# Attention layer with a quantised feed-forward: orders and waits of five places in an eight-core kernel

### What is the reference?

```python
xn = layernorm(x)
# local attention: window of K = 17 keys, 16 heads of 64
q = ln(silu(xn @ Wq)); k = ln(silu(xn @ Wkv[:, :C])); v = silu(xn @ Wkv[:, C:])
width, sharp = ...                      # from silu(xn @ Wwin + bwin)
soft_mask = sigmoid((width - rel) * sharp)
attn = softmax(scores - (1 - soft_mask) * 1e4)
a = silu((sum of attn[w] * v[l + w - 8]) @ Wout)
# feed-forward: h on a grid of 1/256, GELU interpolated between 33 points
h = round256(xn @ w1 + b1); h = round256(pwl_gelu(h))
f = round256(h @ w2 + b2)
out = x + a + f
```

### Which lines change?

Five places, and three moves of buffers that they need:

- The wait for the value stores goes from the end of stage A to the head of stage B, into SP alone. So that no buffer of stage B lies where a store may still be reading, two of the three mask tiles `dm` and the softmax sums move in SBUF.
- POOL clears the padded softmax tiles `pn` one by one after the mask work of tiles 1 and 2, not both ahead of it, and DVE waits for each at its first use, not for both at the start.
- On ACT the tanh of the output of tile it - 3 comes ahead of the exponential of tile it.
- In stage C `ix` waits until `hm` of three steps before is done (the last reader of its buffer), not until `yq` of that step is.
- The first group's four banks are evicted at step 35, not 37; and the w1 groups are issued in the order 4, 3, 5, 6, 7 at steps 0, 4, 6, 8, 10, not 4, 5, 3, 6, 7 at steps 0, 1, 4, 6, 8.

```diff
-        dm = [at("dm%d" % i, WORK + (40320, 30720, 33792)[i], [128, 768], F32) for i in range(3)]
+        dm = [at("dm%d" % i, WORK + (40320, 36864, 29696)[i], [128, 768], F32) for i in range(3)]
...
-                sync.wait_ge(v_st[0], 16 * 10)
-                sync.wait_ge(v_st[1], 16 * 8)
...
         with nc.Block() as blk:
             @blk.sync
             def _(sync):
+                sync.wait_ge(v_st[0], 16 * 10)
+                sync.wait_ge(v_st[1], 16 * 8)
...
-                for i in range(2):
-                    gp.memset(pn[i][:], 0.0).then_inc(c_pad, 1)
                 for n in range(1, NT + 3):
                     if n < NT:
                         mask_arg(gp, n)
+                    if n <= 2:
+                        gp.memset(pn[n - 1][:], 0.0).then_inc(c_pad, 1)
...
-                v.wait_ge(c_pad, 2)
...
                         vraw.join(v)
+                        if m < 2:
+                            v.wait_ge(c_pad, m + 1)
                         if m >= 2:
                             v.wait_ge(c_ptr, m - 1)
...
                         mask(a, it + 1)
+                    if it >= 3:
+                        out_tanh(a, it - 3)
                     n = it
                     if 0 <= n < NT:
                         a.wait_ge(c_sh, n + 1)
                         a.activation(lg[n % 3][:], lg[n % 3][:], AF.Exp).then_inc(c_exp, 1)
-                    if it >= 3:
-                        out_tanh(a, it - 3)
...
-                    if st >= 37 and (st - 37) % 16 == 0:
-                        grp = (st - 37) // 16
+                    if st == 35 or st > 37 and (st - 37) % 16 == 0:
+                        grp = (st - 35) // 16
...
                         if g >= 3:
-                            a.wait_ge(f_yq, g - 2)
+                            a.wait_ge(f_hm, g - 2)
                         a.activation(ix[g % 3][:], ps1(g), AF.Identity, bias=b1i[:, g % FC:g % FC + 1], scale=1.0
...
-                    if st in (0, 1, 4, 6, 8):
-                        w1_load(gp, {0: 4, 1: 5, 4: 3, 6: 6, 8: 7}[st])
+                    if st in (0, 4, 6, 8, 10):
+                        w1_load(gp, {0: 4, 4: 3, 6: 5, 8: 6, 10: 7}[st])
```

More of the change, by code:

```diff
@@ L698, in build_nc @@
         pt = [at("pt%d" % i, WORK + 25600 + 2048 * i, [128, 1024], BF16) for i in range(2)]
-        nmx = [at("nmx%d" % i, WORK + 29696 + 64 * i, [128, H], F32) for i in range(2)]
-        sme = [at("sme%d" % i, WORK + 29824 + 64 * i, [128, H], F32) for i in range(2)]
-        rsm = [at("rsm%d" % i, WORK + 29952 + 64 * i, [128, H], F32) for i in range(2)]
+        nmx = [at("nmx%d" % i, WORK + 43392 + 64 * i, [128, H], F32) for i in range(2)]
+        sme = [at("sme%d" % i, WORK + 43520 + 64 * i, [128, H], F32) for i in range(2)]
+        rsm = [at("rsm%d" % i, WORK + 43648 + 64 * i, [128, H], F32) for i in range(2)]
         def ptr(n):
```

### What did one profiled run look like?

The page is one execution under the profiler, slowest core; times in us unless marked ns, Lnnn a source line. Parts: engine busy times, 40 slices in busy tenths (PEclk is TensorE's granted clock), DMA queues, the critical chain, the costliest instruction groups (busy, mean ns, idle before and its releaser), DMA issues.

```text
span 887.2 us, 17296 instructions; the slowest of 8 cores (867.5 to 887.2 us)
## 1 busy us (share of the span) xinstructions
PE 762.8 (86%) x5729; PEld 366.9 (41%) x5808; DVE 680.6 (77%) x822; ACT 584.8 (66%) x805; POOL 365.8 (41%) x248
## 2 busy tenths in 40 slices
PE   0797899996962878789689969999999999999998
PEld 0343454443531444454234324444444444444443
DVE  2466989996855778874968997997979979777752
ACT  1468998895973555556768766766757667586720
POOL 1021433231535667645645543544535435344310
PEclk9998999997985989999979989999999999999999
DMA  8992564552492989566972105325244252342583
GB/s 175 197 168 59 72 119 96 99 96 36 80 142 62 195 200 229 186 222 183 178 124 80 48 30 128 116 84 164 74 120 130 76 163 84 106 133 73 154 277 138
DMA packets 75383, 113.05 MB, mean 127 GB/s; under 512 B 7296, under 2 KB 54400, under 8 KB 75040
## 3 DMA queue, kind: packets, MB, share of 16 engines
q1 hardware_dynamic: 58816, 84.53, 30.9%
q0 software_dynamic: 14032, 25.23, 21.5%
q10 hardware_dynamic: 2448, 2.19, 0.8%
HBM read 116.15 MB, written 29.39 MB: 164 GB/s over the span
## 4 chain that ended last, share of the span: by engine, by line
PE 22%; DVE 20%; issue 7%; DMA 3%; DVEq 1%; ACT 1%; SPq 0%; ACTq 0%
DVE ghi L997 13%; PE PB L951 7%; PE PA L951 7%; DVE yq L1001 5%; PE PT L308 5%; PE PA L308 4%; DMA xe<-res 2%; DMA out<-xe 2%; DVE hm L1039 1%; PE PA L324 1%; DVE yo L1030 0%; ACT ix L1060 0%; DVEq L44 0%; DVEq L996 0%; DVEq L995 0%
## 5 line engine op out<-in xcount | busy, mean ns | idle before, releaser
L1099 POOL TENSOR_TENSOR ghi<-ghi,glo 128x512 f32<-128x512 f32 x128 | 192.7, 1506 | 239.2 <-ACT ghi L1078 239.2
L997 DVE SCALAR_TENSOR_TENSOR ghi<-hm,ghi 128x512 f32<-128x512 int32 x128 | 171.3, 1338 | 0.1
L427 POOL TENSOR_TENSOR sv<-sv,bmean 128x1024 f32<-128x1024 f32 (+1 forms) x33 | 62.7, 1915 | 176.8 <-DVE bvar L480 176.8
L308 PE MATMUL PA<-xnT,w1t 128*128 128x512 bf16 x504 | 121.4, 383 | 7.8 <-DVE hm L1039 7.2
L308 PE MATMUL PT<-xnT,w1t 128*128 128x512 bf16 x499 | 120.7, 382 | 2.6 <-PEq L706 1.9
L1060 ACT ACTIVATE ix<-PT,b1i 128x512 bf16<-128x512 f32 x64 | 43.9, 686 | 75.0 <-DVE yq L1001 57.4
L1001 DVE SCALAR_TENSOR_TENSOR yq<-glo,ghi 128x512 int32<-128x512 f32 x128 | 92.4, 722 | 0.2
L1075 ACT ACTIVATE glo<-ix,cg 128x512 f32<-128x512 bf16 x128 | 90.9, 710 | 0.3
L1078 ACT ACTIVATE ghi<-ix,cg 128x512 f32<-128x512 bf16 x128 | 90.8, 710 | 0.0
L951 PE MATMUL PA<-w2t,hidA 128*128 128x512 bf16 x250 | 75.5, 386 | 14.3 <-ACT hidA L1072 8.1
L308 PEld LDWEIGHTS PA<-xnT,w1t 128*128 128x128 bf16 x512 | 50.2, 98 | 68.4 <-issue 9.3
(11 more groups left out here) (117 smaller groups left out, 1260.9 us busy)
## 6 DMA issues: line engine op xcount, KB each, us to landing
w2t<-w2b SPq DMA_DIRECT2D x110, 256.0 KB, 3.0
xr<-xm SPq DMA_DIRECT2D x16, 512.0 KB, 9.2
w2b<-w POOLq DMA_DIRECT2D x16, 512.0 KB, 8.2
xa<-xm SPq DMA_DIRECT2D x16, 512.0 KB, 5.7
w1t<-w POOLq DMA_DIRECT2D x8, 1024.0 KB, 20.4
res<-att SPq DMA_DIRECT2D x16, 512.0 KB, 5.3
vw<-v_s SPq DMA_DIRECT2D x32, 192.0 KB, 4.4
xe<-res SPq DMA_DIRECT2D x24, 256.0 KB, 3.9
```

Source lines behind the costliest of these rows:

```text
L308: ins = pe.matmul(ps1(g), w1t[:, (i // 4) * 4096 + kc * 512 + (i % 4) * 128:(i // 4) * 4096 + kc * 512 + (i % 4 + 1) * 128], xnT[:, kc * T ...
L427: gp.tensor_tensor(s, s, m.unsqueeze(2).broadcast_to([np_, H, D]), ALU.subtract).then_inc(p_c, 1)
L997: vraw.step(v.scalar_tensor_tensor(ghi[g % 3][:], hm[g % 3][:], 4.0, ghi[g % 3][:], ALU.mult, ALU.mult))
L1099: gp.tensor_tensor(ghi[g % 3][:], ghi[g % 3][:], glo[g % 3][:], ALU.subtract).then_inc(f_dg, 1)
```

### How fast was the old version?

| what | value |
|---|---|
| time, median of 3 | 895.51 us |
| profiled execution: time, span of its slowest core | 888.76 us, 887.2 us |
| spans of the eight cores | 867.5 to 887.2 us |
| busy share of the span: PE, DVE, ACT, POOL | 86%, 77%, 66%, 41% |
| 262 to 285 us (A to B): PE busy, granted clock | 3.10 us of 23.00, 0.57 |
| 285 to 390 us (B): PE and DVE busy | 82.39 and 85.03 us of 105.00 |
| 415 to 526 us (C, first part): PE and DVE busy | 91.20 and 97.42 us of 111.00 |
| 526 to 753 us (C, middle): PE and DVE busy | 223.19 and 199.90 us of 227.00 |
| starts of two `ghi` on DVE, one step apart | 507.31 and 510.45 us |

### Faster or slower?

Run time went down by 3.4%.

The changed kernel takes 865.88 us (median of 5 runs), against 891.03 us for the kernel before on the same chip; the ratio is 0.9661, 95% interval 0.9622 to 0.9700, so it is faster by 27 to 34 us. (Two of the five runs had one die at a lower clock and are not in the ratio.) The profiled execution took 857.66 us; its cores span 842.1 to 856.1 us, against 867.5 to 887.2 us before.

A forecast was written before the change was run, and what follows sets the result against it. Bound by a barrier between the first stages, mostly DVE in attention, DVE's 3.14 us steps in the early feed-forward, then PE from about 526 us. 895.5 - 7 - 6 - 5 - 5 = 872.5 us; 873 likeliest, range 860 to 886.

The forecast's parts named there:

- The boundary: Between stages A and B: DVE starts near 265.6 us instead of 272.65, gaining 7 us, all on the path.
- The tanh ahead of the exponential: In attention: DVE's 22.5 us wait for the output tanh mostly goes; counted at 6 us.
- The first eviction two steps earlier: In the feed-forward: PE's 5.1 us wait goes, as the banks are full two steps earlier; 5 us.
- The index pass that starts earlier: In the feed-forward: GELU passes and POOL come 0.6 us earlier, DVE's step 2.85 us; 5 us with smaller eviction waits.
- The order of the weight groups: In the feed-forward's first part: weight groups and PE bind part of DVE's shorter step; no gain of its own.
- Smaller waits at later evictions: In the feed-forward: smaller waits at later evictions, counted together with the index pass at 5 us.
- The way to the other side that was feared: In the feed-forward: POOL's subtraction stalls every `yq`, about 3.4 us per step, about 906 us; slower by over 0.5%: 0.05.

### Why was the prediction right in the whole and off in its parts?

The forecast was 873 us, a gain of 22.5; measured were 865.88 us and a ratio of 0.9661, some 30 us. That the sum came near is in part luck: the tanh and the first eviction were counted at 11 us and gave about 2, while the index pass and the order of the weights gave far more than the 5 counted. The main cause of the outcome is the first part of the feed-forward, which became 18.8 us shorter up to its second eviction (171.05 to 152.26, median of eight cores): DVE's step fell there from 3.14 us to 2.28, as its slope is no longer held by POOL's subtraction (0.68 us in place of 1.75), and PE no longer stands for a late weight group. Two lines share it: the index pass that no longer waits for `yq`, and the fourth weight group that no longer stands behind the fifth. With the index wait alone put back this stretch was 11.5 us longer, with the weight order alone put back 9.5 us, with the eviction alone put back 0.4 us; the parts do not simply add, as with the new index wait alone in the kernel before the stretch was 9.1 us shorter. These are landmarks of one execution each; the whole times of these runs are too scattered to tell the parts.

- **The boundary, 7 us: right.** With the store wait left to SP alone and the clears behind the mask work, the time from PE's first scores to DVE's first sum went from 8.33 to 1.32 us, and no later stretch grew by it. The two moves were not run apart.
- **The tanh ahead of the exponential, 6 us: wrong.** DVE's wait for the tanh did fall, from a median of 26.2 to 16.5 us, but the step that failed was that this time would come off the stage: from its first to its sixteenth sum the stage gave 0.9 us, and with the order alone put back it was 1.5 us longer. DVE's idle time fell by 8.0 us and its busy time rose by 8.3 for the same operations, since its shift (`lg<-lg,nmx`, ahead of the exponential), and at times the multiplication behind it, now more often met POOL's addition of the residual and was held by it (51 of 120 shifts, 22 before, 26 with the order put back).
- **The first eviction two steps earlier, 5 us: wrong in cause.** PE's wait of 5.1 us was real and is gone, but it goes as well with the eviction left at step 37, where PE waits 0.26 us. DVE evicted late because its steps were long. That the banks are full two steps earlier, as assumed, no longer holds with short steps: DVE waits 2.76 us for PE there.
- **The index pass that starts earlier, 5 us: right in mechanism, too small.** DVE's slope (`ghi<-hm,ghi`) did leave the shadow of POOL's subtraction of the two GELU values, but DVE's step was put at 2.85 us and came to 2.28, the pace of ACT's four passes, and to 2.59 on average where PE binds (two steps of 2.32 and 2.86). Over all eight cores and the first 34 steps, 185 of 272 slopes took over 1.4 us before, and 24 in the changed kernel.
- **The order of the weight groups, counted only as a limit: the largest miss.** In the kernel before, PE stood 3.1 to 8.8 us for the fourth group, but this cost little: DVE's steps were the slower ones, and on seven cores the stall freed the slope from POOL's subtraction for the next steps. Those cores came to step 20 (where DVE scales the bias b2) between 62.9 and 68.0 us after the start of the feed-forward, and core 6, which the stall did not free, at 66.6. With short steps nothing is left to win back: with the old order alone put back PE stood 9.41 us there on the profiled core, and 6.5 to 10.3 us on the eight.
- **Smaller waits at later evictions, part of the 5 us of the index pass: none.** From the second to the eighth eviction both kernels take 291.7 to 291.8 us (medians); PE was busy for 98.8 to 100% of that stretch before as well.

The way to the other side that was feared, POOL's subtraction under every `yq` and a step of 3.4 us, did not come: on the slowest cores `yq` rose from 722 to 793 ns on average, while the slope fell from 1338 to 826.

Why a step was 3.14 us: a slope that starts with POOL's subtraction already running ends about 0.55 us after it. In the kernel before 482 of 1024 slopes were of this kind, with a mean of 1.74 us; the other 542 took 0.68. With the old wait ACT began its four passes at the end of `yq`, POOL's subtraction came 2.7 us later, that is just ahead of the slope one step on (506.92 and 507.31 us), the slope was held, and the `yq` behind it came late by the same amount: a phase that keeps itself. The Trainium skill, page "SBUF — State Buffer", section "Who interferes with whom", says that a DVE instruction with two SBUF inputs contends with a GpSimd instruction that reads SBUF, and that the later one is blocked in full. The trace agrees: 1.74 against 0.68 us, while `hm`, with one input in PSUM, kept its 0.75 us under the same subtraction.

That it is the phase and not the old wait by itself that costs was shown by a run of the changed kernel with the old wait, in which one DVE operation, the scaling of the bias b2, was moved from step 20 to step 5: the stretch to the second eviction took 154.29 us, against 163.78 with the operation at step 20, and 152.26 with the new wait. With the new wait the phase does not keep itself: there too the b2 scaling at step 20 brought back a long step on every core, but after steps of 3.1 and 3.9 us the next took 2.1 and 2.3.

### What carries over to other kernels?

Where an operation has two durations in one loop, look at what runs on the neighbour engine when it starts: an average of 1338 ns was a mix of about 0.68 and 1.75 us. Before pricing a wait on the engine that binds, ask whether it is a symptom; here the eviction wait went away when the steps before it became shorter. And once a stage speeds up, a late transfer that was hidden in its slack is paid in full: change pace and arrival together.

### What did the runs show of the hardware that was not expected?

One DVE operation of 0.7 us switched the pace for the next sixteen steps, in either direction. In the kernel before, core 6 came to its scaling of the bias b2 locked (slopes held by POOL's subtraction) and left it free (DVE's timeline of core 6):

```profile
466.14 1.75 DVE L997 SCALAR_TENSOR_TENSOR ghi<-hm,ghi 128x512 f32<-128x512 int32 x1
...
469.27 1.76 DVE L1047 TENSOR_SCALAR b2b<-b2b 128x1024 f32<-128x1024 f32 x1
...
473.76 0.68 DVE L997 SCALAR_TENSOR_TENSOR ghi<-hm,ghi 128x512 f32<-128x512 int32 x1
```

Core 0, whose phase the stall at the fourth weight group had already freed, came to it free and left it locked, for sixteen slopes, up to the first eviction (DVE's timeline of core 0):

```profile
468.81 0.69 DVE L997 SCALAR_TENSOR_TENSOR ghi<-hm,ghi 128x512 f32<-128x512 int32 x1
...
471.13 0.69 DVE L1047 TENSOR_SCALAR b2b<-b2b 128x1024 f32<-128x1024 f32 x1
471.74 1.75 DVE L997 SCALAR_TENSOR_TENSOR ghi<-hm,ghi 128x512 f32<-128x512 int32 x1
...
474.87 1.75 DVE L997 SCALAR_TENSOR_TENSOR ghi<-hm,ghi 128x512 f32<-128x512 int32 x1
```

On the other six cores it went as on core 0. The same program thus ran at 3.14 or at 2.3 to 2.9 us per step by the time at which one DMA landed: the fourth group came 33.9 us after the start on core 6 and 35.6 to 39.5 us on the others. Core 6, the only one that the stall did not free early, had the shortest span of all, 867.5 us. The b2 scaling itself shows the two durations, with a single input: 1.76 us on core 6, where POOL's subtraction had begun 0.39 us before it, and 0.69 on core 0, where that began after it. The Trainium skill, page "SBUF — State Buffer", section "Who interferes with whom", says that a `tensor_scalar` can enter a two-port mode and can then contend with GpSimd; this agrees with the two rows above.

The stall at the fourth weight group also cost PE its clock. In the run with the old order of the groups PE stood 9.41 us, and these stretches of that core (start and end, length, busy us of PE, PEld, DVE, ACT and POOL, granted clock, DMA share and GB/s) lie before and after:

```profile
420.00:430.00 10.00, 9.11 (x43) 3.82 (x41) 9.52 (x14) 10.00 (x19) 8.31 (x7) 1.00 1.07 177
439.50:443.00 3.50, 3.41 (x9) 1.21 (x10) 0.00 (x0) 0.00 (x0) 0.00 (x0) 0.50 1.05 122
```

The granted clock was 1.00 before and 0.50, that is 1.2 GHz, for the eight matmuls after, which took 3.57 us in place of 1.89.
